# First cross attention: two transfers issued by ScalarE, the neighbour chain behind the scores, the pooled tile mixed first

**Profiler page.** How to read it: one execution, slowest core, us unless ns; L and a number is a source line. 1 busy time by engine, 2 the same in 40 slices (tenths; PEclk the granted TensorE clock), 3 DMA queues, 4 the chain that set the end, 5 groups by cost and what they waited for, 6 DMA issues and landing times.

```text
span 108.5 us, 2607 instructions
## 1 busy us (share of the span) xinstructions
PE 100.2 (92%) x979; PEld 83.7 (77%) x979; DVE 68.4 (63%) x219; ACT 49.9 (46%) x134; POOL 13.6 (13%) x41
## 2 busy tenths in 40 slices
PE   6999899999999999999999896989898979999991
PEld 6783777778699999999988554555676758999990
DVE  0312637695674966657765779798976495585562
ACT  5120632458555644244673579595900440652210
POOL 2601004302130200003122110101003000200000
PEclk9999999999999999999999999999999999999999
DMA  2899999999999910000000000000000000000000
GB/s 47 265 363 414 378 309 413 417 428 423 435 431 404 394 60 3 0 0 6 0 0 3 0 0 0 6 0 0 0 6 0 0 0 6 0 0 0 0 6 24
DMA packets 3339, 14.22 MB, mean 131 GB/s; under 512 B 504, under 2 KB 1152, under 8 KB 2432
## 3 DMA queue, kind: packets, MB, share of 16 engines
q1 hardware_dynamic: 3328, 14.06, 33.6%
HBM read 13.99 MB, written 0.07 MB: 130 GB/s over the span
## 4 chain that ended last, share of the span: by engine, by line
PE 70%; DVE 14%; DMA 6%; ACT 2%; issue 2%; SPq 2%; POOL 1%; DVEq 0%
PE PS L998 65%; DVE nmx L688 7%; DMA ctxT<-in_early 6%; PE PS L1314 3%; DVE ctxN L698 1%; PE PS L1179 1%; DVE ex L510 1%; ACT xe L943 1%; DVE mx L508 1%; DVE m L445 1%; POOL rs L345 1%; DVE ctxT L698 1%; ACT vb L861 1%; ACT e L879 1%; PE PS L1111 0%
## 5 line engine op out<-in xcount | busy, mean ns | idle before, releaser
L998 PE MATMUL PS<-yT,wab 128*128 128x128 f32 x120 | 14.8, 276 | 0.0
L936 ACT ACTIVATE sa<-PS,head 128x128 f32<-128x128 f32 x32 | 9.3, 367 | 11.0 <-PE PS L998 11.0
L998 PEld LDWEIGHTS PS<-yT,wab 128*128 128x128 f32 x120 | 14.0, 192 | 0.1
L943 ACT ACTIVATE xe<-PS,nmx 128x512 f32<-128x512 f32 x16 | 10.8, 686 | 4.2 <-DVE nmx L688 4.2
L1314 PEld LDWEIGHTS PS<-head,xe 128*128 128x128 f32 x64 | 6.7, 140 | 6.9 <-ACT xe L943 5.4
L1314 PE MATMUL PS<-head,xe 128*128 128x128 f32 x64 | 10.0, 283 | 2.1 <-ACT xe L943 1.0
L688 DVE TENSOR_REDUCE nmx<-PS 128x1 f32<-128x512 f32 x16 | 9.9, 684 | 2.3 <-PE PS L998 2.3
L616 DVE SCALAR_TENSOR_TENSOR hT<-PS,head,sa 128x128 f32<-128x128 f32 x28 | 8.0, 344 | 3.5 <-ACT sa L936 1.8
L998 PE MATMUL PS<-blank 128*128 128x128 f32 (+1 forms) x41 | 8.4, 339 | 1.0 <-POOL blank L332 1.0
L998 PE MATMUL PS<-wdn,hT 128*128 128x128 f32 x64 | 8.4, 277 | 0.0
L345 POOL TENSOR_TENSOR rs<-mv,half 128x1 f32<-128x1 f32 x7 | 4.0, 571 | 33.3 <-DVE mv L404 31.0
(11 more groups left out here) (250 smaller groups left out, 189.7 us busy)
## 6 DMA issues: line engine op xcount, KB each, us to landing
wab<-in_wab SPq DMA_DIRECT2D x4, 1024.0 KB, 16.0
wgu<-in_wgu SPq DMA_DIRECT2D x1, 2304.0 KB, 24.9
wdn<-in_wdn SPq DMA_DIRECT2D x4, 512.0 KB, 16.7
wdo<-in_wdo SPq DMA_DIRECT2D x1, 1152.0 KB, 26.9
ctxT<-in_early SPq DMA_DIRECT2D x2, 512.0 KB, 6.0
ctxN<-in_ctxN SPq DMA_DIRECT2D x1, 1024.0 KB, 9.0
w<-in_w SPq DMA_DIRECT2D x1, 512.0 KB, 9.4
w<-in_w SPq DMA_DIRECT2D x1, 384.0 KB, 6.9
```

What stands on the lines that cost most here:

```text
L936: a.activation(sa[:, n % 4], PS[:, ab_banks(e, f)[0], f * P:(f + 1) * P], ACT.Silu, bias=cv(C_B1A + n)).then_inc(s["sa"], 1)
L943: a.activation(xe[:, n % 3], PS[:, s_bank(n), :], ACT.Exp, bias=nmx[:, n:n + 1], accum_out=smx[:, n:n + 1]).then_inc(s["xe"], 1)
L998: return t.matmul(o, lhsT, rhs, start=start, stop=stop, skip_group_check=True)
```

**Starting point.**

- median of 3 runs: 110.51 us (110.42 to 110.96)
- the profiled execution: 110.47 us, span 108.5 us, granted TensorE clock 1.0
- TensorE busy: 92% of the span
- VectorE, ScalarE, GpSimd busy: 63%, 46%, 13%
- last part of ctxT landed: 9.00 us
- scores of the first cross attention end: 10.12 us
- x1, the sublayer's result, starts: 16.74 us
- SyncE issues the pair matrices, then ctxT: 1.62 us, 2.09 us
- neighbour scores, 16 instructions: 0.42 us
- two 128-column products, start to start: 0.22 us
- transfers, whole span: 14.22 MB, nearly all by 40 us

**Computes.**

```python
def _L0_xattn_ref(char_emb, subword_emb, Wq_c, bq_c, Wk_s, bk_s, Wv_s, bv_s, Wq_s, bq_s, Wk_c, bk_c, Wv_c, bv_c, Wg, bg):
    Q_char = _linear(char_emb, Wq_c, bq_c)
    K_sub = _linear(subword_emb, Wk_s, bk_s)
    V_sub = _linear(subword_emb, Wv_s, bv_s)
    scores = jnp.einsum('bqh,bkh->bqk', Q_char, K_sub) * scale
    char2sub = jnp.einsum('bqk,bkh->bqh', jax.nn.softmax(scores, axis=-1), V_sub)
    Q_sub = _linear(subword_emb, Wq_s, bq_s)
    K_char = _linear(char_emb, Wk_c, bk_c)
    V_char = _linear(char_emb, Wv_c, bv_c)
    scores2 = jnp.einsum('bqh,bkh->bqk', Q_sub, K_char) * scale
    sub2char = jnp.einsum('bqk,bkh->bqh', jax.nn.softmax(scores2, axis=-1), V_char)
    sub2char = _interp_linear(sub2char, L_char)      # 512 rows down to 32: the two middle neighbours of each 16
    gate = jax.nn.sigmoid(_linear(jnp.concatenate([char2sub, sub2char], axis=-1), Wg, bg))
    return gate * char2sub + (1 - gate) * sub2char

x = x + _L0_xattn_ref(_layernorm(x), ctx_1024, ...)
# then: differential attention, a mixture of 8 experts, a second cross attention,
# a causal self attention, a second mixture of 8 experts
```

**Change tried.** SyncE no longer brings the pair matrices and the first four matrices of w0 (W_VS, W_GC, W_VC, W_GS); ScalarE issues both as its first instructions. ctxT comes in three parts (two batches, one, one) and ctxN in two halves, laid out chunk by chunk, ahead of the last two matrices of w0. On TensorE the pair product and the kqT product stand behind the scores, the bias products of E and B between the scores of the first and the second part, and the filling matmuls ahead of the scores are gone. The first matmuls of filling are 7, not 6. The product of the gate matrices (hg) stands between the two halves of the transposes, one gate product moved behind the pooled product. kqT is copied by VectorE and not by ScalarE, the second half of p0T by ScalarE and not by VectorE; pcN comes before the neighbour softmax's last steps and pcT before vcg. The products with pcT come before those with paBD. Some semaphores are merged under new names (oml and mask2 as shares, gl and xb_part as shares_used, neg_id and wneg as negated).

```diff
-FILL = dict(start=6, s0=1, x=4, y5=1, v3=1, s3=3, o3=2)
+FILL = dict(start=7, x=4, y5=1, v3=1, s3=3, o3=2)
 PIECES = dict(g=4)
+CTX_PARTS = ((0, 2), (2, 3), (3, 4))
 
...
             sp.dma_start(head[:], A["early"][:, A_HEAD:A_HEAD + N_HEAD]).then_inc(s["head_in"], 16)
-            sp.dma_start(pair[:], A["early"][:, A_PAIR:A_PAIR + 2 * P + 1]).then_inc(s["pair_in"], 16)
+            for i, (b, end) in enumerate(CTX_PARTS):
+                part = slice(b * NCTX, end * NCTX)
+                sp.dma_start(ctxT[:, part], A["early"][:, A_CTX + part.start:A_CTX + part.stop]).then_inc(s[f"ctxT{i}_in"], 16)
             for h in range(2):
-                half_ctx = slice(h * 2 * NCTX, (h + 1) * 2 * NCTX)
-                sp.dma_start(ctxT[:, half_ctx], A["early"][:, A_CTX + half_ctx.start:A_CTX + half_ctx.stop]).then_inc(s[f"ctxT{h}_in"], 16)
-            sp.dma_start(w0[:, W_VS:W_H], A["w0"]).then_inc(s["w0_in"], 16)
-            sp.dma_start(ctxN[:], A["ctxN"]).then_inc(s["ctxN_in"], 16)
+                tiles = slice(h * B * KC // 2, (h + 1) * B * KC // 2)
+                sp.dma_start(ctxN[:, tiles], A["ctxN"][:, tiles]).then_inc(s[f"ctxN{h}_in"], 16)
+            sp.dma_start(w0[:, W_VST:W_H], A["w0"][:, W_VST:W_H]).then_inc(s["w0t_in"], 16)
             sp.dma_start(con[:], A["con"]).then_inc(s["con_in"], 16)
...
+            v.wait_ge(s["kq_mm"], 1)
+            v.tensor_copy(kqT[:], PS[:, 3, 0:P]).then_inc(s["kqT"], 1)
+            v.wait_ge(s["p0_turned"], 1)
+            v.tensor_copy(p0T[:, 0:2, :], PS[:, 4, 0:2 * P].rearrange("p (c k) -> p c k", c=2)).then_inc(s["p0T_first"], 1)
             v.wait_ge(s["s2_mm"], 1)
             sc2 = PS[:, 5, 0:2 * L].rearrange("p (r s) -> p r s", r=2)
             v.tensor_reduce(m2[:, 0:2], sc2, AX, ALU.max).then_inc(s["v_step"], 1)
             v.wait_ge(s["v_step"], step())
             v.tensor_tensor(s2[:], sc2, m2[:, 0:2].unsqueeze(2).broadcast_to([P, 2, L]), ALU.subtract).then_inc(s["s2"], 1)
-            v.wait_ge(s["p0_turned"], 1)
-            v.tensor_copy(p0T[:, 0:2, :], PS[:, 4, 0:2 * P].rearrange("p (c k) -> p c k", c=2)).then_inc(s["p0T"], 1)
-            v.wait_ge(s["p0_turned"], 2)
-            v.tensor_copy(p0T[:, 2:4, :], PS[:, 6, 0:2 * P].rearrange("p (c k) -> p c k", c=2)).then_inc(s["p0T"], 1)
             v.wait_ge(s["sum0"], 1)
             v.reciprocal(m0[:, 5:6], m0[:, 4:5]).then_inc(s["r0"], 1)
             v.wait_ge(s["e2"], 2)
             v.reciprocal(m2[:, 4:6], m2[:, 2:4]).then_inc(s["v_step"], 1)
-            v.wait_ge(s["v_step"], step())
+            step()
+            v.wait_ge(s["r0"], 1)
+            v.wait_ge(s["pc_mm"], 1)
+            v.tensor_scalar(pcN[:], PS[:, 0, 0:P], m0[:, 5:6], None, ALU.mult).then_inc(s["pcN"], 1)
+            v.wait_ge(s["v_step"], steps[0])
             v.tensor_scalar(p2[:], e2[:, 0], m2[:, 4:5], None, ALU.mult).then_inc(s["v_step"], 1)
             v.wait_ge(s["v_step"], step())
             v.scalar_tensor_tensor(pa[:], e2[:, 1], m2[:, 5:6], p2[:], ALU.mult, ALU.add).then_inc(s["v_step"], 1)
             v.wait_ge(s["v_step"], step())
-            v.wait_ge(s["r0"], 1)
-            v.wait_ge(s["pc_mm"], 1)
-            v.tensor_scalar(pcN[:], PS[:, 0, 0:P], m0[:, 5:6], None, ALU.mult).then_inc(s["pcN"], 1)
             v.transpose(paT[:], pa[:]).then_inc(s["v_step"], 1)
             v.wait_ge(s["v_step"], step())
...
+            a.dma_start(pair[:], A["early"][:, A_PAIR:A_PAIR + 2 * P + 1]).then_inc(s["pair_in"], 16)
+            a.dma_start(w0[:, W_VS:W_VST], A["w0"][:, W_VS:W_VST]).then_inc(s["w0_in"], 16)
             a.wait_ge(s["half"], 1)
             a.activation(warm[:], half[:], ACT.Exp)
             a.wait_ge(s["mqk_mm"], 1)
             a.activation(mqk[:], PS[:, 3, 0:P + 1], ACT.Copy).then_inc(s["mqk"], 1)
             a.wait_ge(s["mkq_mm"], 1)
             a.activation(mkq[:], PS[:, 6, 0:P + 1], ACT.Copy).then_inc(s["mkq"], 1)
-            a.wait_ge(s["kq_mm"], 1)
-            a.activation(kqT[:], PS[:, 3, 0:P], ACT.Copy).then_inc(s["kqT"], 1)
             a.wait_ge(s["m0b"], 1)
             for h in range(2):
                 part = slice(h * NCTX // 2, (h + 1) * NCTX // 2)
                 a.activation(e0[:, part], PS[:, 0, part], ACT.Exp, bias=m0[:, 1:2], accum_out=m0[:, 2 + h:3 + h]).then_inc(s["e0"], 1)
+            a.wait_ge(s["p0_turned"], 2)
+            a.activation(p0T[:, 2:4, :], PS[:, 6, 0:2 * P].rearrange("p (c k) -> p c k", c=2), ACT.Copy).then_inc(s["p0T_second"], 1)
             a.wait_ge(s["s2"], 1)
             for r in range(2):
                 a.activation(e2[:, r], s2[:, r], ACT.Exp, scale=SC0, accum_out=m2[:, 2 + r:3 + r]).then_inc(s["e2"], 1)
             a.wait_ge(s["hg_mm"], 1)
             a.activation(w0[:, W_H:W_G + 1], PS[:, 3, 0:2 * P].rearrange("p (w d) -> p w d", w=2), ACT.Copy).then_inc(s["hg"], 1)
+            a.wait_ge(s["pc_turned"], 1)
+            a.activation(pcT[:], PS[:, 4, 0:P], ACT.Copy).then_inc(s["pcT"], 1)
             a.wait_ge(s["vcg_mm"], 1)
             a.activation(vcg[:], PS[:, 3, 0:2 * P].rearrange("p (w d) -> p w d", w=2), ACT.Copy).then_inc(s["vcg"], 1)
-            a.wait_ge(s["pc_turned"], 1)
-            a.activation(pcT[:], PS[:, 4, 0:P], ACT.Copy).then_inc(s["pcT"], 1)
...
             mm(PS[:, 4, 0:P], mqk[:, 0:P], yT[:], start=False).then_inc(s["qp_mm"], 1)
+            mm(PS[:, 5, 2 * P:2 * P + 1], yT[:], mqk[:, P:P + 1], stop=False)
+            mm(PS[:, 5, 2 * P:2 * P + 1], for_all(cv(C_BQC)), cv(C_BKS), start=False).then_inc(s["qbk_mm"], 1)
+            gate(for_all(cv(C_BG)), ident, start=True)
+
+            def scores0(i):
+
+                t.wait_ge(s[f"ctxT{i}_in"], 16)
+                for b in range(*CTX_PARTS[i]):
+                    last = mm(PS[b * L:(b + 1) * L, 0, :], qpT[:, b * L:(b + 1) * L], ctxT[:, b * NCTX:(b + 1) * NCTX])
+                return last
+
+            t.wait_ge(s["qpT"], 1)
+            scores0(0)
+            t.wait_ge(s["bvd"], 3)
+            mix(E_BANK, for_all(bvd[:, 1:2]), ident, start=True)
+            mix(B_BANK, for_all(bvd[:, 0:1]), ident, start=True)
+            mix(B_BANK, ident, x0d[:])
+            scores0(1)
+            scores0(2).then_inc(s["s0_mm"], 1)
             t.wait_ge(s["pair_in"], 16)
             mm(PS[:, 6, 0:P + 1], pair[:, 0:P], pair[:, P:2 * P + 1]).then_inc(s["mkq_mm"], 1)
             mm(PS[:, 3, 0:P], pair[:, P:2 * P], for_all(cv(C_BKC)), stop=False)
-            gate(for_all(cv(C_BG)), ident, start=True)
-            t.wait_ge(s["bvd"], 2)
-            mix(E_BANK, for_all(bvd[:, 1:2]), ident, start=True)
             t.wait_ge(s["mkq"], 1)
             mm(PS[:, 3, 0:P], mkq[:, 0:P], yT[:], start=False).then_inc(s["kq_mm"], 1)
-            mix(B_BANK, for_all(bvd[:, 0:1]), ident, start=True)
-            mm(PS[:, 5, 2 * P:2 * P + 1], yT[:], mqk[:, P:P + 1], stop=False)
-            mm(PS[:, 5, 2 * P:2 * P + 1], for_all(cv(C_BQC)), cv(C_BKS), start=False).then_inc(s["qbk_mm"], 1)
-            t.wait_ge(s["bvd"], 3)
-            mix(B_BANK, ident, x0d[:])
-            fill(0, FILL["s0"])
-            t.wait_ge(s["qpT"], 1)
-            for b in range(B):
-                if b % 2 == 0:
-                    t.wait_ge(s[f"ctxT{b // 2}_in"], 16)
-                last = mm(PS[b * L:(b + 1) * L, 0, :], qpT[:, b * L:(b + 1) * L], ctxT[:, b * NCTX:(b + 1) * NCTX])
-            last.then_inc(s["s0_mm"], 1)
             t.wait_ge(s["qbk"], 1)
             mm(PS[:, 5, 0:2 * L], for_all(cv(C_BQS)), for_all(cv(C_BKC), 2 * L), stop=False)
             for b in range(B):
@@ -1102,41 +1111,43 @@
                 for b in range(B):
                     last = mm(PS[b * L:(b + 1) * L, 5, r * L:(r + 1) * L], near[:, LO + r, b], kqT[:, b * L:(b + 1) * L], start=False)
             last.then_inc(s["s2_mm"], 1)
-            t.wait_ge(s["w0_in"], 16)
-            mm(PS[:, 3, 0:P], w0[:, W_VC], w0[:, W_GS])
-            mm(PS[:, 3, P:2 * P], w0[:, W_VS], w0[:, W_GC]).then_inc(s["hg_mm"], 1)
             for h in range(2):
                 t.wait_ge(s["e0"], h + 1)
                 for c in range(h * KC // 2, (h + 1) * KC // 2):
                     last = t.transpose(PS[:, 4 + 2 * h, (c % 2) * P:(c % 2 + 1) * P], e0[:, c * P:(c + 1) * P], ident)
                 last.then_inc(s["p0_turned"], 1)
                 if h == 0:
-                    gate(for_all(cv(C_BVS)), w0[:, W_GC])
-            t.wait_ge(s["ctxN_in"], 16)
+                    t.wait_ge(s["w0_in"], 16)
+                    mm(PS[:, 3, 0:P], w0[:, W_VC], w0[:, W_GS])
+                    mm(PS[:, 3, P:2 * P], w0[:, W_VS], w0[:, W_GC]).then_inc(s["hg_mm"], 1)
             for c in range(KC):
                 if c == 0:
-                    t.wait_ge(s["p0T"], 1)
+                    t.wait_ge(s["ctxN0_in"], 16)
+                    t.wait_ge(s["p0T_first"], 1)
                 if c == KC // 2:
-                    t.wait_ge(s["p0T"], 2)
+                    t.wait_ge(s["ctxN1_in"], 16)
```

(49 more changed lines are left out.)

**Forecast.** Bound by ctxT's transfer, then one long serial chain to x1: plus 0.9 us behind the scores, minus 0.4 us from earlier scores, so x1 0.4 to 0.5 us later; predicted 110.8 us, range 109.7 to 111.8.

**After the run.** Slower: a run takes 3.3% more time than it did.

The changed kernel took 115.48 us (median of 4 runs, 113.6 to 116.68) against 110.66 us before (4 runs). The ratio of the runs that can be compared is 1.033, 95% interval 1.0255 to 1.0406: slower, beyond the range of the prediction.

A forecast was written before the change was run, and what follows sets the result against it.

The forecast's parts named there:

- the 256 KB of gate matrices: Transfers: travelling beside ctxT, they were to cost it about 0.63 us.
- Its last part: Transfers: the last part of ctxT was to land near 9.15 us, 0.15 us later than before.
- The rival named in the prediction: Second queue fills idle transfer engines: ctxT lands at 8.2 us, kernel takes 109.8 us; chance of faster 0.34.
- one issue of 0.47: SyncE's queue: without the pair matrices, ctxT's issue was to come forward by about 0.47 us.
- Splitting ctxT: Scores: one batch left behind the last part, not two, 0.54 us less; scores end near 9.75, 0.4 us earlier.
- The chain behind the scores: From the scores' end to x1: neighbour chain, gate product and mixing were to add 0.9 us together.
- The transposes: Behind the scores: start some 2.0 us after them instead of 1.61, 0.4 us later, through the neighbour chain.
- the gate product and the mixing: Before the tanh: gate product moved ahead adds 0.1 us; tanh waiting for two more products adds 0.4 us.
- x1 followed the tanh: End of the mixing: x1 was to follow the tanh by 0.96 us.

The follow-up runs named there:

- second trace: The changed kernel run once more, unaltered, for another trace and more times: 114.81 us (4 runs, 111.29 to 115.25), against 110.52 before on the same chip.
- first trace: The profiled execution of the changed kernel in its first measurement, nothing further altered: 115.74 us (span 113.7).

**Why the prediction was wrong: the transfer that paid was not the one that was priced.**

**The main cause.** The prediction charged the 256 KB of gate matrices, which ScalarE now issues beside SyncE's queue, to ctxT alone, the last transfer that TensorE waited for: 0.63 us. They fell on head (identity and first weights), the first one, and the prediction had head's landing and TensorE's start on it unchanged. ScalarE issued the gate matrices at 1.15 us, at the moment when SyncE issued head (229.5 KB), and head landed at 6.22 us and not at 3.84. With the gate matrices alone held back until head had landed, head took 2.7 us again and ten runs took 111.14 to 112.0 us, median 111.47. With them issued early, seven of eight runs took 113.6 to 116.68 us and one 111.29; the two medians are 115.48 and 114.81. That is 3.3 to 4 us of a loss of 4.3 to 4.8, by one transfer: in part as a later start, in the larger part through TensorE's speed behind it.

The Trainium skill, on the page "DMA: Bandwidth & Descriptors", section "Queues, rings and completion order", says that each transfer engine goes round between the queues that have work, a packet at a time; section "Issuing engines are not separate DMA queues" adds that transfers of all issuing engines interleave on the same 16. The traces agree in that head's landing moved from 2.7 to 5.1 us after issue when the gate matrices were issued beside it, and that both landed nearly together (6.22 and 6.41 us); the turns of single packets are not shown here.

**The clock, a step that was missing.** The prediction had no term for TensorE's speed. In every trace here TensorE starts slow: the filling matmuls take 421 ns each where later ones of the same shape take 275. Before, it went straight from filling to head's matmuls at 3.88 us, the clock rose at 4.36 us, and all behind it ran at full speed. After the change it idled 1.97 us, and from 7.54 us the granted clock stood at 0.50 (1.2 GHz) until past 14 us; in a second trace, with a gap of 0.79 us, matmuls ran at the low rate from the first one on head on. With ten more filling matmuls over the gap, and head late as well (5.22 us), the scores ended 4.87 us behind the first matmul on head, not 8.10 or 8.32: the half speed cost 3.2 to 3.4 us. That kernel took 112.85 us and not less, as its filling ran 1.3 us past head's landing.

The Trainium skill, "TensorE: Matmul & The Clock Gate", Part 1, says of the clock: "the default state is throttled, and activity releases the throttle". The 421 ns at the start and the half speed behind the gap agree with it, while a gap of 0.92 us in another trace was followed by full speed; when a gap brings the low rate stays open. It also warns that the clock's trace events can be unreliable; the second trace, with 1.92 us for four score instructions and no clock event at all, agrees.

**ctxT.** Its last part was to land near 9.15 us, 0.15 later than before. It landed at 8.85 and 8.99 us in the two traces of the changed kernel, at 8.72 with the new queue alone and at 9.42 with more filling, and no matmul of the changed kernel waited for it. The rival named in the prediction, in which the second queue costs ctxT nothing and it lands at 8.2 us, was not right either: its own terms give 8.53 (9.00 minus one issue of 0.47), and with both of ScalarE's transfers held back until head had landed it landed at 7.15. Like the forecast, it looked at ctxT alone.

**The scores.** Splitting ctxT was to leave one batch of scores behind the last landing and not two, 0.54 us less. That step failed too, and not only because of the late head. With the order of work changed and no second queue the last part of ctxT landed at 8.89 us and the scores ended at 10.21. The bias products of E and B, moved between the parts, held the last scores up 0.27 us past the landing. Behind it came 1.05 us, not 0.54: the score products of two batches start within 0.01 us of each other and run side by side, so that one batch alone would take about as long as two (an estimate from their starts).

**The chain behind the scores.** It was to be 0.9 us longer and was: 7.52 us against 6.62 in the traces of the new order at full speed in which nothing else was waited for. That the neighbour chain and the new mixing order lengthen it was right; that the sum fits is in part luck, as two shares were off against each other. The transposes came 0.44 to 0.47 us later behind the scores (forecast 0.4). From there to the tanh it took 0.79 us more in the first trace (forecast 0.5 with the gate product and the mixing). And x1 followed the tanh by 0.63 us, not by the 0.96 that the forecast kept, as E and B were complete sooner. With the order alone the kernel took 111.66 us beside 110.41.

**The sum of the traced run.** First matmul on head 2.38 us later (6.26 against 3.88). Half speed 3.2 us. Then minus 1.37 us: from that matmul to the end of the scores it took 6.24 us before and 4.87 at full speed in the new order, as the wait for ctxT (1.01 us) is gone and the pair and kqT products moved behind the scores. The longer chain 0.93 us. Together 5.2 us, as the span shows. The second trace adds up likewise: 1.24 us later, 3.45 at half speed, minus 1.37, plus 0.90, together 4.22, as x1 shows. The prediction had the last term, a part of the third with another name, and neither of the first two.

**What to carry to other kernels.**

Price a transfer that moves to a second queue on everything in flight beside it, the first small tile that starts the work above all, and not only on the last one waited for. Before a matrix engine that has only just been set going, a later start can cost more than its own length: look at what the engine would do after the gap, and keep it busy until the data is there. Work that fills a wait is free only there; behind the wait the same instructions are part of the chain. And before halving the work behind a landing, look in the trace whether its halves run one behind the other or side by side: only in the first case does half of it take half the time.

**What the runs showed of the hardware that was not expected.**

- A gap of 0.79 us at the start, right behind 3.4 us of filling at the low rate, was followed by nearly 8 us of half-speed matmuls in one trace; a gap of 0.92 us was followed by full speed in another. The runs of one unaltered kernel on one chip lay at 111.29 us and at 114.8 to 115.3 us; that this is the same choice between two speeds is likely, but the run at 111.29 was not traced.
- A granted clock of 1.00 in the profile need not mean full speed. One trace held no clock event, and its windows read 1.00 over matmuls that took nearly twice their time (1052 ns median for a score instruction, 604 at full speed); another trace shows the clock at 0.50 with 1062 ns. The windows of all traces read 1.00 over the first filling matmuls too, at 421 ns where 275 is full speed.
- 229.5 KB took 2.7 us with no gate matrices beside them and 3.6 to 5.1 us in the four traces in which 256 KB were issued at the same moment from another queue. The larger ctxT, behind it in its own queue, landed at 8.72, 8.85, 8.99 and 9.42 us there, against 8.99 before.
- Score products of two batches, each on 32 columns of the array, started within 0.01 us of each other: four instructions of 592 to 617 ns took 1.05 us, and eight took 1.35.
